# The 31 taps of a long FIR move to TensorE in 32x32 tiles, and a delta rule's attention is made from 32x32 key blocks

## The edit

All 31 taps go to TensorE. The diagonal blocks are 32x32; four lanes of eight taps each (the last of seven) write to four groups of PSUM partitions, and four groups of channels to four banks. `p_fir` then holds four partial sums for one half sequence; ScalarE copies them to `lanes`, one product with stacked identity blocks adds the four lanes (`join`), and ScalarE copies the sum to `L`. Attention is made from 32x32 blocks of `kn`, without `kdiag`. `p_fir` now takes four PSUM banks and `p_att` two. `p_att` is used twice for a sequence, and its third and fourth group wait for masks of the same sequence. VectorE's taps and its join go away, and GpSimd does nothing but the set-up.

```diff
@@ -597,7 +597,8 @@
 NC_ = S // CS
+LANE_TAPS = (LONG + LANES - 1) // LANES
 BRANCHES = 4
 GH = 128
 
@@ -619,27 +620,26 @@
-        ident, ltaps = sb("ident_c", [D, D]), sb("ltaps", [D, LONG])
-        diag = sb("diag", [D, PE_TAPS, D])
+        stack, ltaps = sb("stack", [D, DH]), sb("ltaps", [D, LONG])
+        diag = sb("diag", [D, LONG, DH])
         vs = sb("vs", [D, 2, DH + S])
-        kdiag = sb("kdiag", [D, NC_, H, CS])
-        acc = sb("acc", [D, 2, S])
+        lanes = sb("lanes", [D, LANES, T])
         p_z = ps("p_zc", [D, 2, T])
-        p_att = ps("p_att", [D, 4, T])
-        p_fir = ps("p_fir", [D, 2, T])
+        p_att = ps("p_att", [D, 2, T])
+        p_fir = ps("p_fir", [D, LANES, T])
...
@@ -649,11 +649,11 @@
-        DVE_TAPS = LONG - PE_TAPS
+        heads = [slice(h * DH, (h + 1) * DH) for h in range(H)]
-            loads = ((wbeta, w["b_proj"]), (headsum, w["headsum"]), (ident, w["ident"]), (ltaps, w["fir_long"]),
+            loads = ((wbeta, w["b_proj"]), (headsum, w["headsum"]), (stack, w["stack"]), (ltaps, w["fir_long"]),
...
@@ -702,13 +702,25 @@
 
             def fir(b, e, h):
 
-                if started(b):
-                    pe.wait_ge(s_joined, 2 * (b - 1) + h + 1)
-                for j in range(PE_TAPS):
-                    lo = DH + h * T - (LONG - 1) + j
-                    mm = nc.tensor.matmul(p_fir[:, h, :], diag[:, j, :], vs[:, e, lo:lo + T],
-                                          start=(j == 0), stop=(j == PE_TAPS - 1))
+                if started(b) or h:
+                    pe.wait_ge(s_long, 2 * b + h)
+                pe.sem_inc(s_turn, 1)
+                for t in range(LANE_TAPS):
+                    for lane in range(LANES):
+                        j = lane * LANE_TAPS + t
+                        if j < LONG:
+                            lo = DH + h * T - (LONG - 1) + j
+                            for g, r in enumerate(heads):
+                                mm = nc.tensor.matmul(p_fir[heads[lane], g, :], diag[r, j, :], vs[r, e, lo:lo + T],
+                                                      start=(t == 0), stop=(t == LANE_TAPS - 1 or j == LONG - 1))
                 mm.then_inc(s_fir, 1)
+
+            def join(b, h):
+                pe.wait_ge(s_lanes, LANES * (2 * b + h + 1))
+                pe.sem_inc(s_turn, 1)
+                for g, r in enumerate(heads):
+                    mm = nc.tensor.matmul(p_fir[r, 0, :], stack[:, :], lanes[:, g, :], start=True, stop=True)
+                mm.then_inc(s_joined, 1)
 
             def step(b, e, i):
                 first = is_first(b)
@@ -729,6 +741,8 @@
                     bank_free(6 + h)
                     nc.tensor.matmul(p_z[:, h, :], wbeta[:, :], seq_cols(X, b, h * T, T),
                                      start=True, stop=True).then_inc(s_z, 1)
+                if from_third(b):
+                    join(b - 2, 1)
                 if not first:
                     fir(b - 1, 1 - e, 0)
                 for i in range(8, 12):
@@ -738,25 +752,32 @@
                     nc.tensor.matmul(p_z[:, i % 2, :], headsum[:, :], src[:, (i % 2) * T:(i % 2 + 1) * T],
                                      start=True, stop=True).then_inc(s_z, 1)
                 if not first:
+                    join(b - 1, 0)
                     fir(b - 1, 1 - e, 1)
                 if first:
-                    pe.wait_ge(s_ready, 3 + PE_TAPS)
-                pe.wait_ge(s_kfirst, b + 1)
-                pe.wait_ge(s_kothers, (H - 1) * (b + 1))
+                    pe.wait_ge(s_ready, 3)
+                pe.wait_ge(s_kn, b + 1)
                 pe.wait_ge(s_kb, b + 1)
                 pe.wait_ge(s_qn, b + 1)
+                if not first:
+                    pe.wait_ge(s_masked, 8 * b)
                 for g in range(4):
-                    if not first:
-                        pe.wait_ge(s_masked, 8 * b)
+                    if g >= 2:
+                        pe.wait_ge(s_masked, 8 * b + 2 * (g - 1))
+                    pe.sem_inc(s_turn, 1)
                     for c in range(8):
                         n = 8 * g + c
-                        mm = nc.tensor.matmul(p_att[:, g, c * 64:(c + 1) * 64], kdiag[:, n, :, :],
-                                              rec[:, n, KB:KB + 2 * DH], start=True, stop=True)
+                        for r in heads:
+                            mm = nc.tensor.matmul(p_att[r, g % 2, c * 64:(c + 1) * 64], kn[r, n * CS:(n + 1) * CS],
+                                                  rec[r, n, KB:KB + 2 * DH], start=True, stop=True)
                     mm.then_inc(s_att, 1)
 
             def late(b):
-                for h in range(2):
-                    fir(b, b % 2, h)
+                join(b - 1, 1)
+                fir(b, b % 2, 0)
+                join(b, 0)
+                fir(b, b % 2, 1)
+                join(b, 1)
 
             pipeline(pe, step, late)
 
@@ -770,11 +791,9 @@
                     if not first and i == 0:
                         act.wait_ge(s_qn, b)
                         act.wait_ge(s_kn, b)
-                        act.wait_ge(s_kfirst, b)
                     if i == 4 and not (isinstance(b, int) and b < 2):
                         act.wait_ge(s_vb, b - 1)
                         act.wait_ge(s_fir, 2 * (b - 1))
-                        act.wait_ge(s_acc, DVE_TAPS * (b - 1))
                         act.wait_ge(s_vout[e], 16 * turn)
                     dst = (qs[:, h * T:(h + 1) * T], ks[:, h * T:(h + 1) * T], vs[:, e, DH + h * T:DH + (h + 1) * T])[p]
                     nc.scalar.activation(dst, p_z[:, h, :], ACT.Silu).then_inc(s_zread, 1)
@@ -786,10 +805,14 @@
                     nc.scalar.activation(beta[:, h * T:(h + 1) * T], p_z[:, h, :], ACT.Sigmoid).then_inc(s_zread, 1)
                 if from_third(b):
                     row_major(b - 2)
+                if from_third(b):
+                    long_out(b - 2, 1)
                 act.wait_ge(s_zread, 12 * b + 4)
                 nc.scalar.activation(rq[:, :], qs[:, :], ACT.Square).then_inc(s_sq, 1)
                 nc.scalar.activation(rk[:, :], ks[:, :], ACT.Square).then_inc(s_sq, 1)
                 nc.scalar.preload_act_table_set(LN_EXP)
+                if not first:
+                    lanes_kept(b - 1, 0)
                 for i in range(8, 12):
                     act.wait_ge(s_z, 12 * b + i + 1)
                     dst = (rq if i < 10 else rk)[:, (i % 2) * T:(i % 2 + 1) * T]
@@ -799,12 +822,20 @@
                 act.wait_ge(s_zread, 12 * b + 12)
                 nc.scalar.activation(rk[:, :], rk[:, :], ACT.Exp, scale=-0.5).then_inc(s_rs, 1)
                 nc.scalar.activation(rq[:, :], rq[:, :], ACT.Exp, scale=-0.5).then_inc(s_rs, 1)
-                act.wait_ge(s_kn, b + 1)
-                if first:
-                    act.wait_ge(s_ready, 1)
-                for h in range(1, H):
-                    r = slice(h * DH, (h + 1) * DH)
-                    nc.scalar.copy(kdiag[r, :, h, :], kn[r, :].rearrange("p (n i) -> p n i", i=CS)).then_inc(s_kothers, 1)
+                if not first:
+                    long_out(b - 1, 0)
+                    lanes_kept(b - 1, 1)
+
+            def lanes_kept(b, h):
+                act.wait_ge(s_fir, 2 * b + h + 1)
+                if started(b) or h:
+                    act.wait_ge(s_joined, 2 * b + h)
+                for g in range(LANES):
+                    nc.scalar.copy(lanes[:, g, :], p_fir[:, g, :]).then_inc(s_lanes, 1)
+
+            def long_out(b, h):
+                act.wait_ge(s_joined, 2 * b + h + 1)
+                nc.scalar.copy(L[:, bass.ds(b * S + h * T, T)], p_fir[:, 0, :]).then_inc(s_long, 1)
 
             def row_major(b):
 
@@ -815,39 +846,21 @@
 
             def late(b):
                 row_major(b - 1)
+                long_out(b - 1, 1)
+                for h in range(HALVES):
+                    lanes_kept(b, h)
+                    long_out(b, h)
                 row_major(b)
 
             pipeline(act, step, late)
 
         @block.gpsimd
         def _(pool):
-            nc.gpsimd.memset(kdiag[:, :, :, :], 0.0).then_inc(s_ready, 1)
             nc.gpsimd.memset(vs[:, :, 0:DH], 0.0).then_inc(s_ready, 1)
             nc.gpsimd.memset(V[:, :].rearrange("p (b c) -> p b c", c=ROW)[:, :, 0:PAD], 0.0).then_inc(s_ready, 1)
             pool.wait_ge(s_w, 112)
-            for j in range(PE_TAPS):
-                nc.gpsimd.tensor_scalar(diag[:, j, :], ident[:, :], ltaps[:, j:j + 1], None, ALU.mult).then_inc(s_ready, 1)
-            pool.wait_ge(s_ready, 3 + PE_TAPS)
-
-            def long_out(b):
-
-                pool.wait_ge(s_acc, DVE_TAPS * (b + 1))
-                pool.wait_ge(s_joined, 2 * (b + 1))
-                nc.gpsimd.tensor_tensor(L[:, bass.ds(b * S, S)], acc[:, 0, :], acc[:, 1, :], ALU.add).then_inc(s_long, 1)
-
-            def step(b, e, i):
-                pool.wait_ge(s_rs, 2 * b + 1)
-                if not is_first(b):
-                    pool.wait_ge(s_att, 4 * b)
```

(42 more changed lines are left out.)

## What the kernel has to compute

```python
H, DK, DV = (4, 32, 32)
CS = 32
FIR_S, FIR_L = (3, 31)

def delta_rule(q, k, v, beta):
    ...
    q, k = (l2n(q), l2n(k))
    v = v * beta[..., None]
    kb = k * beta[..., None]
    ...
    strict_lo = jnp.tril(jnp.ones((CS, CS), bool), -1)
    A = jnp.where(strict_lo, kb @ jnp.swapaxes(k, -1, -2), 0.0)
    eye = jnp.eye(CS, dtype=q.dtype)
    Tinv = jax.scipy.linalg.solve_triangular(eye + A, jnp.broadcast_to(eye, A.shape), lower=True, unit_diagonal=True)
    ...
    def step(S, xs):
        q_i, k_i, u_i, w_i = xs
        attn = jnp.where(strict_up, 0.0, q_i @ jnp.swapaxes(k_i, -1, -2))
        ...

def _forward(hidden_states, ...):
    q = jax.nn.silu(dwconv(hs @ q_proj_w.T, q_conv_w)).reshape(b, l, H, DK)
    k = jax.nn.silu(dwconv(hs @ k_proj_w.T, k_conv_w)).reshape(b, l, H, DK)
    v = jax.nn.silu(dwconv(hs @ v_proj_w.T, v_conv_w)).reshape(b, l, H, DV)
    beta = jax.nn.sigmoid(hs @ b_proj_w.T)
    delta = tr(delta_rule(tr(q), tr(k), tr(v), jnp.swapaxes(beta, 1, 2)))
    ...
    long_ = fir(v, fir_long_w)
    ...
```

## Baseline

| what | value |
|---|---|
| time before, median of 3 runs | 2859.68 us (2859.51 to 2862.02) |
| the profiled execution's own time | 2854.78 us |
| its span in the profile | 2852.9 us |
| mean granted TensorE clock | 0.903 |
| busy share of the span: TensorE, VectorE, ScalarE, GpSimd | 78%, 55%, 32%, 22% |
| TensorE and VectorE busy in 1740 to 1800 us | 56.9 and 57.8 of 60 us |
| first convolutions of the second sequence on TensorE | 1404.84 us |
| starts of kn on VectorE in two sequences that follow each other | 1574.92 and 1638.19 us |
| last step of the last solve on VectorE | 1924.69 us, 1.16 us long |
| one ScalarE copy from PSUM, 128x512 f32 (mean, an earlier stage) | 588 ns |

### Its profile

How to read it: one execution, slowest core, us unless ns; L and a number is a source line. 1 busy time by engine, 2 the same in 40 slices (tenths; PEclk the granted TensorE clock), 3 DMA queues, 4 the chain that set the end, 5 groups by cost and what they waited for, 6 DMA issues and landing times. The chain is left out here.

```text
span 2852.9 us, 38552 instructions
## 1 busy us (share of the span) xinstructions
PE 2232.4 (78%) x13000; PEld 1159.0 (41%) x13000; DVE 1564.8 (55%) x2450; ACT 919.6 (32%) x1356; POOL 614.0 (22%) x394
## 2 busy tenths in 40 slices
PE   7677777777999999995899999846769976589920
PEld 1222222222444444441444445415646535368820
DVE  7788888861111110003469999995745543734434
ACT  6555555553222222224232332201123342112223
POOL 3455555530000000001001111001113310440045
PEclk9799999998999999997899999968978885799965
DMA  1000000001000000000203322224631102039932
GB/s 60 13 1 0 0 0 0 0 1 41 1 0 0 0 0 0 0 0 26 59 14 104 90 66 67 66 59 163 215 71 23 15 1 105 31 99 288 286 107 80
DMA packets 205776, 153.43 MB, mean 54 GB/s; under 512 B 110962, under 2 KB 179506, under 8 KB 205490
## 3 DMA queue, kind: packets, MB, share of 16 engines
q1 hardware_dynamic: 186258, 133.81, 16.5%
q0 software_dynamic: 5632, 12.59, 1.3%
q10 hardware_dynamic: 13824, 6.30, 0.8%
HBM read 89.74 MB, written 50.33 MB: 49 GB/s over the span
## 5 line engine op out<-in xcount | busy, mean ns | idle before, releaser
L323 POOL TENSOR_TENSOR read<-state,crow 128x1024 f32<-128x1024 f32 x128 | 301.1, 2355 | 228.1 <-DVE state L354 156.2
L354 DVE TENSOR_TENSOR_SCAN state<-decay,inject 128x1024 f32<-128x1024 f32 x128 | 290.9, 2278 | 0.0
L588 DVE SCALAR_TENSOR_TENSOR X<-p_out,scales,X 128x512 f32 (+1 forms) x16 | 12.0, 750 | 492.5 <-PE p_out L534 492.5
L246 PE MATMUL p_y<-read,ident_a 128*128 128x512 f32 x512 | 272.8, 617 | 6.4 <-DVE X L362 6.3
L709 PE MATMUL p_fir<-vs,diag 128*128 128x512 f32 x480 | 216.9, 611 | 37.6 <-DVE acc L931 37.6
L526 PE MATMUL p_hid<-act,h 128*128 128x512 f32 x512 | 221.6, 593 | 7.5 <-DVE act L582 7.5
L526 PE MATMUL p_hid<-gate,h 128*128 128x512 f32 x512 | 221.0, 592 | 0.0
L310 ACT COPY crow<-p_row 128x512 f32<-128x512 f32 x256 | 140.2, 588 | 199.3 <-POOL read L323 163.2
L340 DVE TENSOR_TENSOR inject<-p_row,dtx 128x512 f32<-128x512 f32 x256 | 170.5, 688 | 60.8 <-PE p_row L261 48.1
L724 PE MATMUL p_zc<-X,wconv 128*128 (+1 forms) x384 | 170.9, 605 | 19.2 <-DVE wconv L859 19.2
L261 PE MATMUL p_row<-parts,select 96*128 (+1 forms) x256 | 104.2, 409 | 101.0 <-ACT crow L310 86.4
(11 more groups left out here) (256 smaller groups left out, 3595.0 us busy)
## 6 DMA issues: line engine op xcount, KB each, us to landing
wts<-in_experts SPq DMA_DIRECT2D x96, 384.0 KB, 4.2
scan_in<-record_scratch SPq DMA_DIRECT2D x32, 768.0 KB, 4.3
record_scratch<-rec SPq DMA_DIRECT2D x8, 2560.0 KB, 11.6
slot_scratch<-zeros SPq DMA_DIRECT2D x12, 512.0 KB, 4.9
xin<-slot_scratch SPq DMA_DIRECT2D x96, 64.0 KB, 4.0
result_scratch<-ys ACTq DMA_DIRECT2D x96, 64.0 KB, 3.8
V<-vs SPq DMA_DIRECT2D x8, 512.0 KB, 6.3
upper_scratch<-upper SPq DMA_DIRECT2D x32, 128.0 KB, 3.3
```

The source lines that it names most:

```text
L246: mm = nc.tensor.matmul(p_y[:, h, :], ident[:, :], read[:, n % READS, h * T:(h + 1) * T], start=(n == 0), stop=(n == NSTATE - 1))
L323: nc.gpsimd.tensor_tensor(read[:, n % READS, :], state[:, n % 2, :], crow[:, n % 2, :], ALU.mult).then_inc(s_read, 1)
L354: nc.vector.tensor_tensor_scan(state[:, n % 2, :], decay[:, n % 2, :], inject[:, n % 2, :], 0.0, ALU.mult, ALU.add).then_inc(s_state, 1)
```

## On the chip

The kernel now needs 4.9% more time.

The changed kernel takes 3000.16 us in the median of four runs (2994.71 to 3006.72) against 2860.85 before: 1.0492 times as long, 95% interval 1.0465 to 1.0519, so 139 us slower. The profiled execution spans 2994.7 us at a mean granted TensorE clock of 0.871, against 2852.9 us at 0.903. The forecast was 3000 us.

What follows compares the result with a forecast made beforehand. VectorE and TensorE would take turns in one chain, 88 us a sequence: 85 + 6 x 88 + 12 + 33.5 = 659 against 521, started 5 earlier, so about 133 us lost plus gaps; 3000 us, range 2960 to 3070.

Steps and rivals of the forecast that it cites:

- first FIR half: Middle stage, TensorE: sixteen products at a time, 16 x 0.43 = 7 us of a sequence's chain.
- VectorE's relief: Middle stage: taps leave VectorE, 18 to 20 us a sequence, yet the two engines take turns and time is lost.
- The sum of a sequence: Middle stage: one chain from convolution to convolution over both engines, 88 us, where a sequence took 63.3 before.
- convolutions and beta: Middle stage, TensorE: first term of a sequence's chain, 22.7 us.
- low clock after the wait: Convolutions and beta take 3.1 us more because TensorE comes from an idle stretch at a low clock.
- lane copies, norms: Middle stage: lane copies, head sums, logarithm and exponential take 7.5 us of a sequence's chain.
- scaling: Middle stage: scaling takes 6.5 us of a sequence's chain.
- mask, two attention groups: Middle stage, end of a sequence's chain: one mask and two attention groups take 4 us.
- gap in issue before the convolutions: Gaps in issue: no term in the 88 us a sequence, only an unsized "some" beside the 133 us lost.
- The other case, four tiles at a time: FIR on TensorE: if only four of sixteen tiles run together, each first half takes 28 us, the kernel 3140.
- The ends of the stage: Middle stage: start 5 us earlier, 85 for the second sequence, 12 for last upper blocks through DRAM, 33.5 last solve.
- best case: Attention wait met before the solve: sequence about 52 us, set by TensorE, kernel 2785 us; faster had chance 0.04.

## Looking back

### Why the prediction was right

**The main cause.** The attention products went from four PSUM banks to two, and the third and fourth group of a sequence wait for masks that VectorE makes behind its 33.6 us solve. TensorE, which works in order, stands for 26 to 28 us in every sequence and cannot start the next convolutions under the solve; VectorE then stands for 43 to 49 us until the convolutions, the first FIR half and the norms are through. A sequence takes 90 us in place of 63. Two banks alone, put into the old kernel, made it 3055.4 us against 2855.5 for the old kernel beside it; with the masks moved ahead of the solve, the changed kernel took 2814.2 us in place of 3000.2, with all 31 taps on TensorE and two banks.

**That VectorE's relief would not count was right.** The prediction said that 18 to 20 us of taps a sequence leave VectorE, which had set the pace with about 1 us of idle time in 63.3, and that the two engines would nevertheless take turns. VectorE's busy time fell by 166 us in all, and it then waited 272 us for norms in six sequences, where it had waited 2.

**The sum of a sequence was close, with errors that cancel in part.** The prediction added up one sequence along the chain that the new wait makes, from convolutions to convolutions. It had 88 us, and the mean is 89.9. In the sequence from 1565.91 to 1657.31, on TensorE:

| term | predicted us | measured us |
|---|---|---|
| convolutions and beta | 22.7 | 22.7 |
| low clock after the wait | 3.1 | 0 here, 2.1 in the next |
| on ScalarE: sigmoid, copy of the inverse (`rmat`), copy to `L` | 3.7 | 3.7 |
| first FIR half | 7 | 10.1 |
| lane copies, norms | 7.5 | 7.5 |
| scaling | 6.5 | 5.7 |
| solve | 33.5 | 33.6 |
| mask, two attention groups | 4 | 4.4 |
| gap in issue before the convolutions | allowed for in the total | 3.6, every second sequence |
| sum | 88 | 91.4 |

The 3.1 us for a low clock did not fall where they were put. The low clock cost 1.3 us in the attention after the wait (within its 4.4), 2.1 in every second set of convolutions, and 1.5 in the first FIR half.

**The FIR's term was mis-sized.** 16 x 0.43 = 7 us took all sixteen 32x32 tiles to run together at the full clock and at no other cost. At a granted clock of 1.00 a half took 8.0 to 8.6 us, and the first half took mostly 10.1 in the changed kernel, at a granted clock of 0.83 to 0.85. The other case, four tiles at a time, would have been 28 us; it did not come. The Trainium skill, "TensorEngine Tiling (Array Packing)", in its table of theoretical speedups under Overview, gives up to 16 times for 32x32 tiles; the trace agrees that most of it can be had: 248 records in 8.0 us are 32 ns each, where the records of the old kernel's 128x128 products, one after the other, took 430 each, so about 13 at a time.

**The ends of the stage were mis-sized, in ways that partly cancel.** The convolutions of the second sequence started 11.9 us earlier (1392.93), not 5; 7.7 of these come from the first attention, which took 6.2 us in place of 13.9. From there to the end of the last solve it took 677.5 us, not 659: the seven sequences took 622.4 and not 613, and between the last attention and the last solve lay 21.5 us and not 12. So the stage lost 144.5 us where the sum had 133, and the allowance for gaps in the forecast of 3000 covered most of the difference. The upper blocks had gone through DRAM by 2027.2, after the 12 us that were forecast. But the last solve also needs the buffer of the inverse before it, whose four writes started behind them in the same DMA queue at 2027.4 and held VectorE until 2036.9. The old kernel hid all but 1.3 us of this under VectorE's taps.

**The gain that was in the change.** With the wait out of the way the change is worth 41 us (2855.5 to 2814.2): the old kernel with attention from key blocks alone took 2838.9, 17 us less. Of these 7.7 come from the first attention, which took 6.2 us in place of 13.9, and most of the rest from one scaling that no longer took 3.4 us beside GpSimd's filling of the keys in five of the eight sequences. The remaining 25 were not taken apart. The forecast's best case, 52 us a sequence and 2785 if the wait did not arise, was too good. With the masks moved 59.8 us were measured, and TensorE, which was to set that pace, stood idle for 7.1 of them (42.8 us from 1480 to 1840, half of it until the ScalarE copies to `L` had emptied the FIR's banks); the forecast gave no sum for its 52.

### What to carry to other kernels

When PSUM banks are taken from one product to give them to another, look for what has to be read before the smaller set can be written again, and for where that reader's work stands in its own engine's order: a long independent piece ahead of it stops the producer for most of its length, here for 26 to 28 of 33.6 us. Work taken off the pace-setting engine is worth nothing if a new wait makes the engines take turns; add up one period along the new waits before counting busy time. Here one call moved in VectorE's program, with a second buffer for the solve's input and one ScalarE copy moved later, turned 139 us of loss into 41 of gain.

### What the runs showed of the hardware

Sixteen 32x32 products of 512 float32 columns run together, at 32 to 35 ns a record, where the old kernel's 128x128 records took 430 one after the other: four column groups take four different shifted inputs from the same 32 partitions. The granted clock of such stretches, and of others, in the changed kernel (window in us, its length, TensorE busy with its records, granted clock, DMA share, GB/s):

```profile
1565.90:1586.80 20.90, 20.90 (x53) 1.00 0.66 176
...
1592.30:1602.40 10.10, 10.10 (x249) 0.83 0.35 55
...
1611.20:1621.80 10.60, 10.60 (x243) 0.72 0.01 3
...
1650.00:1653.70 3.70, 3.64 (x128) 0.50 0.02 4
...
1885.40:1893.40 8.00, 8.00 (x246) 1.00 0.02 4
```

A level of 0.50 is 1.2 GHz, and figures between 0.50 and 1.00 are means over stretches that hold both levels. The attention right after a wait of 26 us runs wholly at the lower level, 3.64 us against 2.35 before the wait; convolutions that follow at once, as at 1565.9, are at the higher one. So the wait's low clock costs 1.3 us here, and 2.1 more in every second sequence, where a gap in issue of 3.6 us lies between the two.

A FIR half is busy all through, and yet the first one reads 0.50 from 1593.3 to 1596.3 and 1.00 around that. It comes behind a wait of 2.67 us; with the masks moved, where that wait is 0.90 us, the first half is granted 1.00 and takes 8.61. But the length of the wait does not decide alone: behind one of 2.96 us the second half was granted 0.72 in one sequence and 1.00 in another (the two last rows). What decides was not tried and stays open.

The gaps of 3.6 us in issue come once in two sequences, at the turn of TensorE's loop, and neither the kernel before nor the one with two banks alone shows one there. Their cause was not tried either.
